# Root steps moved from GpSimd to VectorE, three products moved to TensorE, loads of the first group ahead, and a new order of issue, in a fused four-layer graph kernel

**Profiler page.** The page is one execution under the profiler, slowest core; times in us unless marked ns, Lnnn a source line. Parts: engine busy times, 40 slices in busy tenths (PEclk is TensorE's granted clock), DMA queues, the critical chain, the costliest instruction groups (busy, mean ns, idle before and its releaser), DMA issues. The chain is left out here.

```text
span 2804.1 us, 62869 instructions
## 1 busy us (share of the span) xinstructions
PE 2381.2 (85%) x25104; PEld 1165.4 (42%) x25104; DVE 2179.0 (78%) x3321; ACT 2062.4 (74%) x1932; POOL 1977.2 (71%) x1789
## 2 busy tenths in 40 slices
PE   4899999999999999999972577888888888878754
PEld 2333333333333333333332344455555455545433
DVE  6699898989989899898977456687877787784355
ACT  5888888888888888888852566767677777676631
POOL 0798898889889889888963446576666676665431
PEclk9999999999999999999985798999999999999976
DMA  8799899989989899898811566556565656565510
GB/s 230 173 201 200 194 200 196 202 193 201 201 195 199 196 200 199 196 200 196 197 45 46 87 116 111 114 106 111 115 117 111 113 116 113 105 115 98 80 46 19
DMA packets 312067, 410.25 MB, mean 146 GB/s; under 512 B 91488, under 2 KB 284640, under 8 KB 286688
## 3 DMA queue, kind: packets, MB, share of 16 engines
q1 hardware_dynamic: 311776, 406.23, 69.3%
HBM read 368.38 MB, written 35.65 MB: 144 GB/s over the span
## 5 line engine op out<-in xcount | busy, mean ns | idle before, releaser
L682 POOL TENSOR_TENSOR f_gate<-rfT,f_sq 128x1024 f32<-128x1024 f32 x512 | 1219.0, 2381 | 226.5 <-DVE f_prod L697 150.0
L615 PE MATMUL PS<-f_h,w_W2T 64*64 64x512 f32 x8192 | 998.9, 591 | 10.0 <-PE PS L615 1.8
L697 DVE SCALAR_TENSOR_TENSOR f_prod<-PS,b2l,f_gate 128x1024 f32<-128x1024 f32 x512 | 657.2, 1284 | 147.3 <-PE PS L615 111.4
L1175 ACT ACTIVATE a_silu<-PS,c_att_b 128x1024 f32<-128x1024 f32 x512 | 545.9, 1111 | 263.0 <-PE PS L1019 262.0
L577 ACT ACTIVATE f_h<-PS,c_b 128x1024 f32<-128x1024 f32 x512 | 556.4, 1112 | 167.2 <-PE PS L597 166.4
L689 DVE TENSOR_REDUCE yT<-f_prod 128x16 f32<-128x1024 f32 x512 | 618.5, 1208 | 0.0
L1019 PE MATMUL PS<-a_outer,a_rows 32*128 32x128 f32 x8192 | 415.1, 306 | 197.5 <-ACT a_silu L1175 135.7
L615 PEld LDWEIGHTS PS<-f_h,w_W2T 64*64 64x64 f32 x8192 | 341.3, 133 | 561.2 <-issue 437.2
L597 PE MATMUL PS<-f_gauss,W1two 64*64 64x512 f32 x4096 | 546.2, 595 | 7.1 <-ACT f_gauss L564 4.8
L1019 PEld LDWEIGHTS PS<-a_outer,a_rows 32*128 32x128 f32 x8192 | 335.6, 203 | 428.1 <-issue 182.2
L1339 POOL TENSOR_TENSOR a_outer<-a_by_i,a_by_j 128x256 f32<-128x256 f32 x512 | 345.2, 702 | 184.7 <-PE PS L1019 171.9
(11 more groups left out here) (254 smaller groups left out, 2217.7 us busy)
## 6 DMA issues: line engine op xcount, KB each, us to landing
f_gauss<-in_adj SPq DMA_DIRECT2D x128, 1024.0 KB, 11.6
f_sq<-adj_sq SPq DMA_DIRECT2D x256, 512.0 KB, 8.4
a_rows<-hw_d SPq DMA_DIRECT2D x1024, 64.0 KB
hw_d<-b_xc SPq DMA_DIRECT2D x16, 512.0 KB, 5.0
hw_d<-b_sq SPq DMA_DIRECT2D x16, 512.0 KB, 6.4
b_x<-in_x SPq DMA_DIRECT2D x8, 512.0 KB, 5.2
x_d<-b_x SPq DMA_DIRECT2D x8, 512.0 KB, 9.2
h_d<-b_h SPq DMA_DIRECT2D x8, 512.0 KB, 3.6
```

The source lines that it names most:

```text
L615: PE.matmul(post("message", c)[rows[b], n, :], W2T[rows[k], rows[fh]], hidden(c, n)[rows[k], b, :], start=not second, stop=bool(second)).t ...
L682: GP.tensor_tensor(by_pair(GATE[c % GATE_BUFS][:]), rf, by_pair(squares), ALU.mult).then_inc(s_gate, 1)
L697: V.scalar_tensor_tensor(PR[c % PR_BUFS][:], post("message", c).rearrange("p b n -> p (b n)"), b2l[:, c % 2:c % 2 + 1], GATE[c % GATE_BUFS ...
L1175: A.activation(SI[p % SI_BUFS][:], PS[:, first:first + 2, :].rearrange("p b n -> p (b n)"), ACT.Silu, bias=cols["att_b1"][:]).then_inc(s_s ...
```

**Starting point.**

| what | value |
|---|---|
| median of 3 runs | 2804.75 us (2801.88 to 2804.91) |
| profiled execution, its time | 2805.9 us |
| profiled execution, its span | 2804.1 us |
| mean granted TensorE clock | 0.938 |
| busy share of the span: PE, DVE, ACT, POOL | 85%, 78%, 74%, 71% |
| flow stage, from the filter stage's barrier | about 1461 us to the end |

**Task.**

```
layer 0: g = exp(coeff*(e - offsets)^2)          # 64 radial functions per pair of nodes
         Wf = ssp(g W1' + b1) W2' + b2           # a filter per pair
         y  = sum_j rf_j * Wf_ij * A_ij^2        # then two dense maps: ssp(y Wd1' + bd1) Wd2' + bd2
layer 1: h  = mobius_add(expmap of (x W'), mapped bias hb)    # hyperbolic, row norms throughout
         x_loc_ij = logmap(h_i, h_j)
         a  = sigmoid(silu([x_self, x_loc] att_w1' + b) att_w2' + b)   # attention over all pairs
         s  = silu([x_self, sum_j a*x_loc*adj] mlp_w1' + b) mlp_w2' + mlp_b2 + x_self
         out = expmap0(silu(logmap0(expmap(s, h))))
layer 2: d^-1/2 adj d^-1/2 x W + b
layer 3: [x, where(deg > 0, adj' (x Ws)/deg + x Wr, 0)] W_upd
```

**Patch.**

- `rsqrt` on DVE replaces the five roots on POOL; the helpers `root` and `at_least` go, and their semaphores.
- The biases bd2 and mlp_b2 are added on PE: before each matmul of y and z a product of one row of ones with the bias row starts the accumulation. POOL's two additions go.
- The product with hb: once, DVE makes whb, the sum of WT*hb over columns (a column of 128); in each group PE multiplies the turned rows bHT with it, eight matmuls with one output column each (fill `d`); DVE copies eight columns from PSUM. POOL's product and DVE's sum go.
- bX is allocated ahead of the stages, and SP loads x of group 0 at the end of its program in the filter stage. `load_rows(0)` moves into `pair`(0), behind the stores of `hw`.
- All ticks are new. Of the numbers only those of PE are shown below; in `lead` on DVE the first addition is now due at 18.875 (40.3125 before), and in `pair` the step that was due at 38.75 is due at 24.5. SP's `lead`, `pair`, `mix` and `last` steps are due earlier too.

```diff
-    "lead": (("y0", 35), ("y1", 35), ("t0", 45.5), ("t1", 46.9375), ("m0", 46.9375), ("m1", 46.9375)),
-    "pair": (("h0", 23.5625), ("h1", 23.5625), ("g", 23.5625), ("y", 23.5625), ("r0", 23.5625),
-             ("r1", 23.5625), ("r2", 23.5625), ("r3", 25.9375)),
-    "mix": (("u0", 13.1875), ("u1", 13.1875), ("v0", 27.5625), ("v1", 27.5625), ("s0", 27.5625),
-             ("s1", 27.5625), ("a0", 27.5625), ("a1", 27.5625), ("z0", 28.0625), ("z1", 28.0625)),
-    "last": (("l0", 15.25), ("l1", 15.25), ("k0", 15.25), ("k1", 17.8125), ("t0", 51.1875), ("t1", 51.1875),
-             ("p0", 57.1875), ("p1", 57.1875), ("p2", 57.1875), ("p3", 57.1875), ("q0", 57.1875),
-             ("q1", 57.1875), ("e0", 57.1875), ("e1", 57.1875)),
+    "lead": (("y0", 18.875), ("y1", 21.5625), ("t0", 25.8125), ("t1", 25.8125), ("m0", 34.4375),
+             ("m1", 47.875), ("d", 47.875)),
+    "pair": (("h0", 3.1875), ("h1", 3.1875), ("g", 5.5), ("y", 5.5), ("r0", 8.4375), ("r1", 8.4375),
+             ("r2", 8.4375), ("r3", 12.125)),
+    "mix": (("u0", 4.125), ("u1", 4.125), ("v0", 15.5625), ("v1", 16.8125), ("s0", 16.8125), ("s1", 21.875),
+             ("a0", 21.875), ("a1", 21.875), ("z0", 22.1875), ("z1", 22.1875)),
+    "last": (("l0", 7.125), ("l1", 7.125), ("k0", 11.375), ("k1", 11.375), ("t0", 32.1875), ("t1", 37.8125),
+             ("p0", 37.8125), ("p1", 37.8125), ("p2", 42.5), ("p3", 42.5), ("q0", 42.5), ("q1", 47.75),
+             ("e0", 47.75), ("e1", 49.4375)),
...
+        def per_tile_and_bias(n, lhs, rhs, bias, h):
+            free(n)
+            for k in range(HALF_GT):
+                PE.matmul(bank(n)[:, k, :], ones[0:1, :], bias[0:1, :], start=True, stop=False)
+                last = PE.matmul(bank(n)[:, k, :], lhs(h * HALF_GT + k), rhs, start=False, stop=True)
+            last.then_inc(s_fill, 1)
...
+            yield at["d"]
+            if g == 0:
+                PE.wait_ge(s_hb, 3)
+            free(num["d"])
+            for k in range(GT):
+                last = PE.matmul(line(num["d"])[:, k:k + 1], bHT[:, k, :], whb[:], start=True, stop=True)
+            last.then_inc(s_fill, 1)
...
+        SP.dma_start(bX[:], x_in[:, 0:GT, :]).then_inc(d_x, 16)
         SP.wait_ge(d_later, 16 * LATER_WEIGHTS)
...
-            yield 48.5625
+            if g == 0:
+                yield -45
+                load_rows(0)
+            yield 42.0625
             SP.wait_ge(b["vt"], g + 1)
...
-            rsum(sB("m2"), bH[:], gives=(b["var"], g))
-            yield 62.4375
-            V.wait_ge(b["mhb"], g + 1)
-            rsum(sB("d4"), bSQ[:])
-            yield 50.1875
-            V.wait_ge(b["sqrt1"], g + 1)
+            rsum(sB("m2"), bH[:])
+            yield -68.3125
+            filled(V, num["d"])
+            own_l.before(V)
+            V.tensor_copy(sB("d4"), line(num["d"])[:, 0:GT]).then_inc(*takes(num["d"]))
+            yield -0.9375
+            ts(sB("r2", 2), sB("r2", 2), MIN_SQ, MA)
+            yield -23.6875
+            rsqrt(sB("rstd", 3), sB("var", 3), sB("h1", 3), sB("w1", 3))
```

More of the change, by code:

```diff
@@ L779, in fill_numbers, with flow_stage @@
     return numbers
-def flow_stage(nc, own, PS, d, W, WrlT, W3, rows, cols, ident, ones, same, by_a, by_m, w2sel, yT, norm):
+def flow_stage(nc, own, PS, d, W, WrlT, W3, rows, cols, ident, ones, same, by_a, by_m, w2sel, yT, norm, bX, d_x):
     V, A, PE, GP, SP = nc.vector, nc.scalar, nc.tensor, nc.gpsimd, nc.sync
@@ L999, in attention @@
             tile = slot * GT + tick // 8 + 1
-            if tick % 8 == 1 and 0 <= tile < TILES and tile <= (slot + 1) * GT:
+            if tick % 8 == 1 and 0 < tile < TILES and tile <= (slot + 1) * GT:
                 load_rows(tile)
@@ L1091, in pair @@
                 for r in (slice(0, NODES), slice(NODES, P)):
-                    last = PE.matmul(line(num["y"])[r, k * NODES:(k + 1) * NODES], ones[:], bMX[:, k, r],
+                    last = PE.matmul(line(num["y"])[r, k * NODES:(k + 1) * NODES], ones[:, 0:NODES], bMX[:, k, r],
                                      start=True, stop=True)
@@ L1276, in last @@
             num = numbers("last", g)
[L1277 removed]
+            yield 2.125
             if g:
@@ L1307, in gp_program @@
         GP.wait_ge(s_hb, 2)
-        own_l, own_m = Order(o_lp), Order(o_mp)
-        def root(own, x, inverse, half_x, sq, norms, done, g):
-            own.before(GP)
-            GP.tensor_scalar(inverse.bitcast(I32), x.bitcast(I32), -0.5, MAGIC, ALU.mult, ALU.add).then_inc(*own.gives())
-            GP.tensor_scalar(half_x, x, -0.5, None, ALU.mult).then_inc(*own.gives())
-            for step in range(3):
-                own.before(GP)
-                GP.tensor_tensor(sq, inverse, inverse, ALU.mult).then_inc(*own.gives())
-                own.before(GP)
-                GP.tensor_tensor(sq, sq, half_x, ALU.mult).then_inc(*own.gives())
-                own.before(GP)
-                GP.tensor_scalar(sq, sq, 1.5, None, ALU.add).then_inc(*own.gives())
-                own.before(GP)
-                GP.tensor_tensor(inverse, inverse, sq, ALU.mult).then_inc(
-                    *own.gives(*((done, g) if step == 2 and norms is None else ())))
-            if norms is not None:
-                own.before(GP)
-                GP.tensor_tensor(norms, x, inverse, ALU.mult).then_inc(*own.gives(done, g))
-        def at_least(own, x):
-            GP.tensor_scalar(x, x, MIN_SQ, None, ALU.max).then_inc(*own.gives())
         def outer(s):
@@ L1346, in lead @@
             num = numbers("lead", g)
-            yield 2
-            GP.wait_ge(d_x, (g + 1) * 16)
-            GP.tensor_tensor(bX[:], bX[:], row(rows["bd2"]), ALU.add).then_inc(b["bias"], 1)
-            yield 61.1875
-            for h in range(2):
-                taken(GP, num[f"m{h}"])
-            GP.wait_ge(b["sum1"], g + 1)
-            GP.tensor_tensor(bSQ[:], bMX[:], row(rows["hb"]), ALU.mult).then_inc(b["mhb"], 1)
-            yield -51.25
-            GP.wait_ge(b["var"], g + 1)
-            at_least(own_l, sB("var", 3))
-            root(own_l, sB("var", 3), sB("rstd", 3), sB("h1", 3), sB("w1", 3), sB("svar", 3), b["sqrt1"], g)
-            yield 80.0625
-            GP.wait_ge(b["n2"], g + 1)
-            root(own_l, sB("s18"), sB("s19"), sB("h1"), sB("w1"), None, b["sqrt2"], g)
-            yield -36.125
+            yield 64
             GP.wait_ge(b["c1"], g + 1)
@@ L1696, in mix @@
             for h in range(2):
-                yield (30, -27.9375)[h]
-                V.wait_ge(f["uu"], 2 * g + 2)
+                yield (24.4375, -46.125)[h]
+                V.wait_ge(f["uu"], g + 1)
+                filled(V, num["u1"])
                 filled(V, num[f"z{h}"])
                 V.tensor_tensor(half(fUU, h), bank(num[f"z{h}"]), half(fUU, h), AD).then_inc(*takes(num[f"z{h}"]))
-            yield -94.5
+            yield 25.875
             V.wait_ge(f["usq"], g + 1)
-            rsum(sF("n1"), fSQ[:], gives=(f["n1"], g))
+            rsum(sF("n1"), fSQ[:])
+            ts(sF("n1"), sF("n1"), MIN_SQ, MA)
+            yield -31.6875
+            rsqrt(sF("in1"), sF("n1"), sF("half"), sF("sq"))
+            yield -66.375
+            tt(sF("sn1"), sF("n1"), sF("in1"), MU)
             ts(sF("x2_1"), x2, -1.0, MU, 1.0, AD)
@@ L1738, in mix @@
             tt(sF("e1"), sF("e1"), sF("n1"), MU)
-            yield -47.8125
+            yield 17.5625
             tt(sF("n2"), sF("n2"), sF("e1"), AD)
-            ts(sF("n2"), sF("n2"), MIN_SQ, MA, gives=(f["n2"], g))
-            yield 52.5625
-            V.wait_ge(f["sqrt2"], g + 1)
+            ts(sF("n2"), sF("n2"), MIN_SQ, MA)
+            yield 16.9375
+            rsqrt(sF("in2"), sF("n2"), sF("half"), sF("sq"))
+            yield -170.625
+            tt(sF("sn2"), sF("n2"), sF("in2"), MU)
             ts(sF("pr"), sF("in2"), MAX_NORM, MU, 1.0, MI)
@@ L1844, in map_bias @@
         def map_bias():
-            ts, tt, stt, recip, rsum, series, blend, _ = ops(own_l)
+            ts, tt, stt, recip, rsum, series, blend, rsqrt = ops(own_l)
             V.wait_ge(s_hb, 1)
@@ L1853, in map_bias @@
             V.tensor_copy(hb2[:], cols["hb2"][:].broadcast_to([P, GT])).then_inc(*own_l.gives())
+            tt(bSQ[:, 0, :], W["WT"][:], rows["hb"][:], MU)
+            rsum(whb[:], bSQ[:, 0, :], gives=(s_hb, 2))
         map_bias()
```

322 lines of the change are left out of this document (156 added, 166 removed).

**Forecast.** No engine fills a slot; the order of the work sets its length. 2805.9 - 11.5 (lead-in) - 48.5 (slots) - 4.1 (tail) = 2741.8, and 1.15 less for the median: 2740 us; 8 in 10 range 2690 to 2808.

**Effect.** New time over old: 0.992, so faster.

The changed kernel takes 2780.19 us, the median of 4 runs (2776.20 to 2783.16); the kernel before, on the same chip, 2804.36 (2801.88 to 2804.91). The ratio is 0.992, with a 95% interval of 0.9908 to 0.9932: faster, as forecast, but by 24 us and not by 65. The profiled execution took 2783.16 us, its span 2781.3.

What follows compares the result with a forecast made beforehand.

Steps and rivals of the forecast that it cites:

- Flow start: Lead-in, y product: PE's doubled records offset POOL's dropped bias addition, 0; 3 us won if free, 7 lost at twice the price.
- the bound of -3 for the lead-in: Lead-in: the smallest gain allowed around -11.5, for a bias at twice its price; the other bound was -19.
- Roots of `lead`: Lead-in: small steps on DVE replace the waits for POOL's two roots, -4.2 and -1.8 us.
- Order in the lead-in: Lead-in: `lead`(1)'s first DVE steps now come before a step of `pair`(0), +5.2 us to the first outer product.
- Rows ahead: Lead-in: `load_rows(0)` comes early, so the outer product, not the rows, gates the first matmul, at about 1557; lead-in -11.5.
- Lumps, order and POOL's delays: Full slot: -1.9 by repriced fills, bias included, -2.0 by spreading the pair lump, -1.6 by fewer POOL delays; together -5.5 us.
- 7 units: Full slot: fills in one attention set, 1.03 us a unit with 1.1 us per set free, costing 6.1 us.
- DVE: +12.7 costed at nothing: Full slot: 63 added small steps less one sum, +12.7 us on DVE, taken as hidden in 27.6 us of idle time.
- Ends of the slots and tail: Slot 0 -10, slot 1 -7, slot 7 -4; tail -4.1 us: z's bias +2.1, two roots -3.1 each.
- C: Rival, all slots: PE's added records eat the order's gain, slots stay, ends give -15.6; 2789 us, chance 0.20.
- A: Rival, full slots: DVE becomes the bound, its waits for ACT and PE stay, slot 151.1; 2828 us, slower, chance 0.13.
- B: Rival, slots: spread fills go free, POOL is never late, a slot ends near DVE's work, 132; 2704 us, chance 0.25.

Runs made afterwards that it cites:

- the second experiment: The changed kernel with bias products 128 rows deep (identity times the bias) in place of one row of ones: 2713.25 us, ratio 0.9722.
- experiments 5 and 6: Against the kernel with 128-row bias products: 5 has the old order's due times, 2811.41 us; 6 has the five roots back on POOL, 2779.02 us.
- experiment 8: The kernel with 128-row bias products, the second group's first DVE `lead` steps again behind the first group's pairs: 2717.51 us, ratio 0.9710.

**Why the prediction was wrong, step by step.**

The step that failed is the price of the bias products, "32 records at 10.3/80 = 0.129, 4.1 us" in a full slot and "at 0.22" in the lead-in. The records were priced as products of 128 rows, in a row of their own, and they alternate with another depth. Before, the two halves of y took 1.98 us together in a full slot, and z 1.98; in the changed kernel (mean of slots 2 to 5) the halves of y take 3.3 each and z 8.1, 10.8 us more in all, where 4.1 were taken. With 128 rows they take 1.98, 1.89 and 3.77, 3.7 more: the price was about right for equal depths. The 7.1 us between the two kernels are the changes, 32 matmuls (two y halves and two z halves of eight) at up to 0.193 us each, and the clock: in slot 4 z's last six, at the lower level, pay 4.19 - 6 x 0.416 = 1.7 more. The 7.1 us stand on PE's queue between sets of attention, and the slot pays 8.8: what waits behind them is DVE, in the three slots 3 to 5 of the changed kernel

```profile
DVE b_x L1466 <- PE PS L1058: 19.8, 3, 6.6
DVE f_uu L1673 <- PE PS L1058: 9.5, 3, 3.4
```

9.8 us a slot for y and z, against 2.5 for y and next to nothing for z in the second experiment.

By the prediction's own steps:

*Flow start: 0 forecast, +4.0 measured.* DVE's second addition of y ends at 1472.85 + 0.69 = 1473.5, against 1469.5 before. PE's matmuls came every 0.72 us, where 0.44 was taken; at the same lower clock the 128-row products of the second experiment come every 0.43. There the granted clock also rose within y, from 0.50 (to 1464.27) to 0.95 (to 1466.67); with the one-row bias it stayed at 0.50 for all of 1461.13 to 1472.85. The loss of 7 at twice the price was not reached; the bound of -3 for the lead-in does not follow from it, as -11.5 + 7 is -4.5.

```profile
1472.85 0.69 DVE L1466 TENSOR_TENSOR b_x<-PS,b_x 128x512 f32<-128x512 f32 x1 [5.10 <-PE PS L1058]
...
1501.39 2.86 POOL L1344 TENSOR_TENSOR b_sq<-r_hb,b_small 128x1024 f32<-128x1024 f32 x1 [53.81 <-DVE b_small L1420]
...
1543.78 1.74 POOL L1361 TENSOR_TENSOR n_vt<-b_poy,b_pt 128x512 f32<-128x512 f32 x1 [17.42 <-DVE b_pt L1420]
...
1560.10 3.50 POOL L1334 TENSOR_TENSOR a_outer<-a_by_i,a_by_j 128x256 f32<-128x256 f32 x6 [13.10 <-DMA a_by_j<-u_d]
1561.44 1.88 PE L1022 MATMUL PS<-a_outer,a_rows 32*128 32x128 f32 x28 [22.05 <-POOL a_outer L1334]
```

*Roots of `lead`: -6.0 forecast.* POOL's last product of `lead`(0), which began at 1503.61 before, begins at 1501.39; with 4.0 lost ahead of it the roots gave 6.2. Not all of that is the root: POOL's bias addition for the next group (L1349) ran from 1486.20 for 2.34 us, and DVE's step of sixteen columns beside it, 2.29 us from 1486.28, ended with it. *Order in the lead-in: +5.2.* VT began at 1540.79 before and begins at 1543.78: from -2.2 to +3.0, 5.2. *Rows ahead:* no wait for rows is left; the first matmul follows the outer product, 22.05 us waited, as said. The lead-in missed its -11.5 by the y alone, within 0.4.

*Lumps, order and POOL's delays: -5.5 with the bias in it.* These were sized too small. Without the 63 Newton steps and with a bias that costs nothing, a full slot is 131.7, 11.5 less than before (the kernel before had 18 of the 63, so a part of the 11.5 is theirs). How much of that is the order and how much POOL's relief is not to be split, since neither pays alone (experiments 5 and 6). The weight loads' wait for outer products, which was to give 1.6, did not shrink: 27.6 us in three slots, 9.2 each as in the earlier trace rows. The waits for rows are gone, and so is the set of 12.31 us of the earlier trace rows with its seven fills; but the set with half of y, a product of `mix` and both `a`, priced at 7 units, stands in ACT's timeline with 2174.01 - 2160.70 = 13.3 us, of which the one-row bias is a part (2139.02 - 2128.54 = 10.5 with 128 rows):

```profile
2160.70 1.11 ACT L1192 ACTIVATE a_silu<-PS,c_att_b 128x1024 f32<-128x1024 f32 x1 [0.68 <-PE PS L1022]
...
2174.01 2.12 ACT L1192 ACTIVATE a_silu<-PS,c_att_b 128x1024 f32<-128x1024 f32 x2
```

*DVE: +12.7 costed at nothing.* Wrong as well: the 63 Newton steps cost 3.6 to 4.2 us a slot, so the cover was there for two thirds of them. The change brought 45 of them; by their number 2.6 to 3.0 us are its own, which is an estimate. The 27.6 us of idle time that were to be the cover are not all waits: in slots 3 to 5 before, 7.7 of the 29.6 idle us of a slot are gaps of 0.03 between 264 instructions, and more steps bring more of them. A step in the mean cost what was taken: the groups of the earlier trace rows are

```profile
L1420 DVE TENSOR_TENSOR f_small<-f_small 128x8 f32<-128x8 f32 x141 | 29.1, 207 | 6.1 <-ACT f_small L1278 1.4
L1414 DVE TENSOR_SCALAR b_small<-b_small 128x8 f32<-128x8 f32 x36 | 7.4, 206 | 2.0 <-ACT b_small L1227 0.8
```

207 ns instead of 187, and the 397 fell to 206. So the 25 us that the higher row would have made of the 63 steps did not come; DVE's busy time in a full slot rose by 7.4 (114.1 to 121.5), not by 12.7, and stayed below the 125 to 130 forecast. Neither mean is the price of a step, though. A small step takes 0.17 us alone, 0.54 beside one of POOL's outer products, as at the end of the lead-in,

```profile
1557.75 0.17 DVE L1420 TENSOR_TENSOR b_small<-b_small 128x8 f32<-128x8 f32 x1
...
1560.10 3.50 POOL L1334 TENSOR_TENSOR a_outer<-a_by_i,a_by_j 128x256 f32<-128x256 f32 x6 [13.10 <-DMA a_by_j<-u_d]
...
1561.35 0.54 DVE L1420 TENSOR_TENSOR b_small<-b_small 128x8 f32<-128x8 f32 x1
```

and up to 2.2 beside one of POOL's full-size passes. Of the 50 steps with the mean 0.397, 33 took 0.17 and four took 2.2, each beside a POOL pass that ended with it; after the change 33 of 36 took 0.17. In slots 3 to 5 the small steps beside POOL's passes of 512 or 1024 columns fell from 9 to 5 a slot, those beside outer products rose from 22 to 40, and what DVE lost by both stayed at some 15 us a slot.

Together, in a full slot: -11.5 + 3.6 + 8.8 = +0.9. The forecast's -5.5 had one cost far too small, one at nothing, and a gain of about half its size.

*Ends of the slots and tail.* Slots 0, 1 and 7 were short of the forecast by 6.7, 4.6 and 4.8; with 128 rows slots 1 and 7 are ahead of it, and slot 0 stays at -2.4; experiment 8 shows that it depends on how far `lead`(1) has come. In the tail the second root of `mix` takes 2.4 us, 2715.71 to 2718.12, as said. The bias in z cost 6.0 there by the second experiment and not 2.1; the rest gained 10.7, not 6.2.

*The rivals.* C gave 2789 and its mechanism, PE's added records eat what the order gives, is the one that decided; it thought the order worth less and the ends more. A's slot of 151.1 us is what the old order gives with the roots on DVE (151.5); there DVE waits 20.8 us a slot for ACT and PE, as A had it, but is busy for 119.7 and not 130.6, so that the sums meet is in part luck. With six steps DVE is the bound, as A said, but by its work and not by waits (3.4 us). B's 2704 is what the change comes to with a bias that fits the array: 2713.

The fastest version with the whole computation kept as it was is the second experiment's, 2713 us; with two Newton steps a root, which are less exact, it is 2696.

**What to carry to other kernels.**

Price an added matmul by its neighbours as well as by its own size: a one-row bias product between 128-row products made both nearly twice as long, and the same bias as a product of the identity with a bias that stands in every partition cost nothing in the whole time. An order and the placing of the work it was made for are one change; tried apart, each was worth nothing or less here. Idle time of an engine covers added work only in part: adding steps and taking steps away shows how much of it. A mean of many small steps can hide a few that stood blocked: look at single ones before pricing with it.

**What was not expected of the hardware.**

The change between a product of 1 or 32 rows and one of 128 took 0.193 us at the granted clock 1.00 (0.416 less 0.223) and 0.30 at the lower level (0.724 less 0.427); 96 rows cost nothing. In the run of such changes in z of slot 4 the granted clock fell from 1.00 to 0.52 though PE was busy throughout. Of the twelve stretches of y and z in slots 2 to 5, seven have a mean granted clock below 1.00 (z 0.95, 0.70, 0.76 and 0.70); with 128 rows all twelve are at 1.00.

Small steps of DVE beside POOL's work took 0.54 or up to 2.2 us in place of 0.17, with the same columns.
